# Mixture-of-experts tower: the first slot's weights go to the other buffer, the expert table runs during the inverse, and the tail is reordered

**Profile.** The page is one execution under the profiler, slowest core; times in us unless marked ns, Lnnn a source line. Parts: engine busy times, 40 slices in busy tenths (PEclk is TensorE's granted clock), DMA queues, the critical chain, the costliest instruction groups (busy, mean ns, idle before and its releaser), DMA issues.

```text
span 474.5 us, 9042 instructions
## 1 busy us (share of the span) xinstructions
PE 439.3 (93%) x3414; PEld 399.2 (84%) x3414; DVE 352.5 (74%) x486; ACT 313.4 (66%) x578; POOL 234.1 (49%) x162
## 2 busy tenths in 40 slices
PE   2889999987799999999999999999999999999993
PEld 1766557433799999999999999999999999999993
DVE  4853965730899679788778888878888888767887
ACT  6863223333974478687867868786876878675492
POOL 3021799740000436486967858686785867231000
PEclk9999999998799999999999999999999999999998
DMA  8354421111000497478657757865775777115505
GB/s 285 101 158 145 158 125 44 46 44 44 1 2 2 147 363 278 165 257 305 238 214 258 275 200 242 302 233 207 286 244 200 273 268 259 46 42 179 189 1 177
DMA packets 28209, 83.08 MB, mean 175 GB/s; under 512 B 3509, under 2 KB 18430, under 8 KB 21382
## 3 DMA queue, kind: packets, MB, share of 16 engines
q1 hardware_dynamic: 23990, 71.49, 43.3%
q0 software_dynamic: 3744, 10.23, 5.9%
q10 hardware_dynamic: 432, 0.79, 0.6%
HBM read 72.78 MB, written 9.31 MB: 173 GB/s over the span
## 4 chain that ended last, share of the span: by engine, by line
PE 64%; DVE 7%; issue 1%; ACT 1%; POOL 1%; DVEq 0%; ACTq 0%; POOLq 0%
PE psum L1101 30%; PE psum L1086 25%; PE psum L1079 4%; PE psum L1081 3%; PE psum L1115 2%; DVE h_lo L1200 1%; POOL h_hi L904 1%; DVE hrow L1399 1%; DVE stats L1383 1%; DVE w_lo L1251 1%; DVE w_lo L1176 0%; DVE w_lo L1171 0%; ACT scratch L969 0%; DVE x_split L1186 0%; ACT L1037 0%
## 5 line engine op out<-in xcount | busy, mean ns | idle before, releaser
L1086 PE MATMUL psum<-x_split,w_hi 128*128 128x256 f32 x736 | 120.8, 287 | 6.8 <-DVE w_lo L1251 3.0
L1101 PE MATMUL psum<-w_hi,h_hi 128*128 128x256 f32 x440 | 126.7, 288 | 0.3 <-DVE h_lo L1200 0.3
L1101 PE MATMUL psum<-w_lo,h_hi 128*128 128x256 f32 x440 | 124.5, 283 | 0.0
L1101 PE MATMUL psum<-w_hi,h_lo 128*128 128x256 f32 x440 | 124.5, 283 | 0.0
L1086 PEld LDWEIGHTS psum<-x_split,w_hi 128*128 128x128 f32 x736 | 102.9, 195 | 8.5 <-DVE w_lo L1171 5.0
L910 POOL DMA_INDIRECT xs<-rows_d,sources x39 | 60.1, 1541 | 56.0 <-DVE sources L1348 38.8
L1200 DVE TENSOR_TENSOR h_lo<-scratch,h_hi 128x1024 fp32r<-128x1024 f32 (+1 forms) x64 | 68.2, 1069 | 25.8 <-POOL h_hi L904 19.9
L1101 PEld LDWEIGHTS psum<-w_hi,h_hi 128*128 128x128 f32 x440 | 84.4, 192 | 0.4 <-issue 0.4
L1101 PEld LDWEIGHTS psum<-w_lo,h_hi 128*128 128x128 f32 x440 | 84.5, 192 | 0.0
L1101 PEld LDWEIGHTS psum<-w_hi,h_lo 128*128 128x128 f32 x440 | 84.4, 192 | 0.0
L917 POOL DMA_INDIRECT ys_d<-y,places x39 | 71.0, 1821 | 16.4 <-DVE y L1216 8.2
(11 more groups left out here) (198 smaller groups left out, 754.3 us busy)
## 6 DMA issues: line engine op xcount, KB each, us to landing
raw<-in_W_dram SPq DMA_DIRECT2D x26, 1024.0 KB, 5.3
odd<-in_W_dram SPq DMA_DIRECT2D x26, 1024.0 KB, 5.1
image<-in_x_dram SPq DMA_DIRECT2D x6, 768.0 KB, 7.2
rows_d<-hrow SPq DMA_DIRECT2D x4, 512.0 KB, 2.9
raw<-ys_d SPq DMA_DIRECT2D x8, 256.0 KB, 4.3
odd<-ys_d SPq DMA_DIRECT2D x8, 256.0 KB, 6.4
image<-in_x_dram SPq DMA_DIRECT2D x4, 384.0 KB, 6.6
b_rows<-in_b_dram SPq DMA_DIRECT2D x1, 1152.0 KB
```

The costliest lines, as they stand in the source:

```text
L1086: mm = pe.matmul(to, w[:, wpar, c, i], x_split[:, par, part, c, :], start=(n == 0 and c == 0), stop=(n == 2 and c == 1))
L1101: mm = pe.matmul(RB[:, 0:M] if last and j else G2[par][:, j * M:(j + 1) * M], h[:, par, ic, j * P:(j + 1) * P], w[:, wpar, ic, :], start=( ...
```

**Timings so far.**

- time, median of 3 runs: 479.15 us (477.42 to 479.25)
- profiled execution: time / span: 476.34 / 474.5 us
- TensorE busy: 439.3 us, 93% of the span
- VectorE busy: 352.5 us, 74%
- ScalarE busy: 313.4 us, 66%
- GpSimd busy: 234.1 us, 49%
- mean granted TensorE clock: 0.986 of full speed
- chain that ended last: TensorE 64%, VectorE 7%, ScalarE 1%, GpSimd 1%

**Task.**

```python
edge = abs(conv(gray(x), scharr)).sum(1) / 2             # (8, 256, 256)
h = layernorm(edge + longconv(edge) + edge * D)
xf = h.reshape(-1, 256)                                  # 2048 tokens
gates = softmax(relu(xf @ Wr1 + br1) @ Wr2 + br2)        # 8 experts
tg, ti = top_k(gates, 2); tg = softmax(tg / 2)
out = silu(xf @ Ws1 + bs1) @ Ws2 + bs2                   # shared expert, 256 -> 1024 -> 256
for e in range(8):
    y = silu(xf @ We1[e] + be1[e]) @ We2[e] + be2[e]
    out = out + sum(tg * (ti == e))[:, None] * y
return layernorm(h + out)
```

**Patch.** The first slot's weights (version 1) go into the buffers that held the shared expert's, and the second slot's (version 2) into `odd`; all later versions alternate from there. The expert table is computed ahead of the wait for the inverse instead of behind the sources of the gather, and the remainders of unit 2's hidden values (`h1l(2, ...)`) move from ahead of that wait to behind the sources. In the tail, `mix(3)`, the moments of tiles 4 to 7, `mix(7)`, `mix(4)` and the last two remainders change places with their neighbours, `scale(0)` stands one remainder later, and the last batch of two tiles becomes two batches of one.

```diff
+    def raw_of(v):
+        return (v + 1) % 2 if v else 0
+    def raw_loads(v):
+        return 16 * (v // 2 + 2) if v % 2 else 16 * max(v // 2, 1)
...
-        BATCHES = ((0, 4), (4, 6), (6, 7), (7, 8))
+        BATCHES = ((0, 8), (8, 12), (12, 14), (14, 15), (15, 16))
...
             def load_w1(v, e):          # load_w2 alike, with s_w2l and raw2
-                if v >= 2:
+                if v == 1:
+                    sp.wait_ge(s_w1l, 1)
+                elif v == 2:
+                    sp.wait_ge(s_inverse, 1)
+                else:
                     sp.wait_ge(s_w1l, v - 1)
-                else:
-                    sp.wait_ge(s_inverse, 1)
-                sp.dma_start(raw1[v % 2], A["W1"][e]).then_inc(s_raw1[v % 2], 16)
+                sp.dma_start(raw1[raw_of(v)], A["W1"][e]).then_inc(s_raw1[raw_of(v)], 16)
...
             deviation(3)                # ScalarE
+            deviation(4)
...
-            h1l(2, 0)
-            h1l(2, 1)
-            dve.wait_ge(keep["s_rows_d"], 16 * PAIRS)
-            give(0)
-            dve.wait_ge(s_inverse, 1)
-            (8 small operations: places and sources)
             (13 small operations: the expert table)
             dve.tensor_copy(slot_e[:], slot_f[:]).then_inc(s_pos, 1)
+            dve.wait_ge(keep["s_rows_d"], 16 * PAIRS)
+            give(0)
+            dve.wait_ge(s_inverse, 1)
+            (8 small operations: places and sources)
+            h1l(2, 0)
+            h1l(2, 1)
             give(1)
...
             mix(1)
             give(LAST)
             mix(2)
+            mix(3)
             h1l(LAST + 2, 0)
-            mix(3)
             h1l(LAST + 2, 1)
-            moments(0, 1, 2, 3)
+            moments(*range(0, 8))
             give(LAST + 1)
-            moments(4, 5, 6, 7)
             mix(6)
+            mix(7)
             h1l(UNITS - 1, 0)
-            mix(7)
+            mix(4)
+            h1l(UNITS - 1, 1)
             scale(0)
-            h1l(UNITS - 1, 1)
-            mix(4)
             dve.wait_ge(s_y, LAST + 2)
             mix(5)
             moments(8, 9, 10, 11)
...
             scale(3)
             normalise(3)
+            scale(4)
+            normalise(4)
```

More of the change, by code:

```diff
@@ L849, in load_w1, with load_w2 @@
             def load_w1(v, e):
-                if v >= 2:
-                    sp.wait_ge(s_w1l, v - 1)
-                else:
-                    sp.wait_ge(s_inverse, 1)
-                sp.dma_start(raw1[v % 2], A["W1"][e]).then_inc(s_raw1[v % 2], 16)
-            def load_w2(v, e):
-                if v >= 2:
+                if v == 1:
[3 more added lines that the diff above has]
+                else:
+                    sp.wait_ge(s_w1l, v - 1)
+                sp.dma_start(raw1[raw_of(v)], A["W1"][e]).then_inc(s_raw1[raw_of(v)], 16)
+            def load_w2(v, e):
+                if v == 1:
+                    sp.wait_ge(s_w2l, 1)
+                elif v == 2:
+                    sp.wait_ge(s_inverse, 1)
+                else:
                     sp.wait_ge(s_w2l, v - 1)
-                else:
-                    sp.wait_ge(s_inverse, 1)
-                sp.dma_start(raw2[v % 2], A["W2"][e]).then_inc(s_raw2[v % 2], 16)
+                sp.dma_start(raw2[raw_of(v)], A["W2"][e]).then_inc(s_raw2[raw_of(v)], 16)
             sp.wait_ge(s_pos, 1)
@@ L881, in store @@
             def store(t0, t1):
-                sp.dma_start(out[t0 // 2:t1 // 2].rearrange("b (h p) m -> p (b h) m", p=P), acc[:, t0:t1, :]
+                sp.dma_start(out.rearrange("b (h p) m -> p (b h) m", p=P)[:, t0:t1, :], acc[:, t0:t1, :]
                              ).then_inc(s_out, 16)
-            for n, (b0, b1) in enumerate(BATCHES):
+            for n, (t0, t1) in enumerate(BATCHES):
                 if n < ACT_BATCHES:
@@ L889, in _ @@
                     sp.wait_ge(s_done, n - ACT_BATCHES + 1)
-                store(2 * b0, 2 * b1)
+                store(t0, t1)
             sp.wait_ge(s_out, 16 * len(BATCHES))
@@ L936, in w1h @@
             def w1h(v):
-                act.wait_ge(s_raw1[v % 2], 16 * (v // 2) + 16)
+                act.wait_ge(s_raw1[raw_of(v)], raw_loads(v))
                 if v >= 2:
                     act.wait_ge(s_g1, PAIRS1 * (v + FIRST - 2))
-                act.activation(w1_hi[:, v % 2], raw1[v % 2], ACT.Copy).then_inc(s_w1h, 1)
+                act.activation(w1_hi[:, v % 2], raw1[raw_of(v)], ACT.Copy).then_inc(s_w1h, 1)
             def w2h(v):
-                act.wait_ge(s_raw2[v % 2], 16 * (v // 2) + 16)
+                act.wait_ge(s_raw2[raw_of(v)], raw_loads(v))
                 if v >= 2:
                     act.wait_ge(s_g2, v + FIRST - 2)
-                act.activation(w2_hi[:, v % 2], raw2[v % 2], ACT.Copy).then_inc(s_w2h, 1)
+                act.activation(w2_hi[:, v % 2], raw2[raw_of(v)], ACT.Copy).then_inc(s_w2h, 1)
             def xh(u):
@@ L1034, in deviation @@
             def deviation(n):
-                t0, t1 = (2 * b for b in BATCHES[n])
+                t0, t1 = BATCHES[n]
                 act.wait_ge(s_mv, t1)
@@ L1040, in normalise @@
                 act.wait_ge(s_shift, n + 1)
-                for t in range(2 * BATCHES[n][0], 2 * BATCHES[n][1]):
+                for t in range(*BATCHES[n]):
                     ins = act.activation(acc[:, t, :], acc[:, t, :], ACT.Identity, bias=shift[:, t:t + 1],
@@ L1170, in w1l @@
                 dve.wait_ge(s_w1h, v + 1)
-                dve.tensor_tensor(w1_lo[:, v % 2], raw1[v % 2], w1_hi[:, v % 2].bitcast(F32), ALU.subtract
+                dve.tensor_tensor(w1_lo[:, v % 2], raw1[raw_of(v)], w1_hi[:, v % 2].bitcast(F32), ALU.subtract
                                   ).then_inc(s_w1l, 1)
@@ L1175, in w2l @@
                 dve.wait_ge(s_w2h, v + 1)
-                dve.tensor_tensor(w2_lo[:, v % 2], raw2[v % 2], w2_hi[:, v % 2].bitcast(F32), ALU.subtract
+                dve.tensor_tensor(w2_lo[:, v % 2], raw2[raw_of(v)], w2_hi[:, v % 2].bitcast(F32), ALU.subtract
                                   ).then_inc(s_w2l, 1)
@@ L1364, in _ @@
             dve.tensor_copy(slot_e[:], slot_f[:]).then_inc(s_pos, 1)
+            dve.wait_ge(keep["s_rows_d"], 16 * PAIRS)
+            give(0)
+            dve.wait_ge(s_inverse, 1)
+            held_row, held_tile = (RB[:, INVERSE + i * SLOT_TILES:INVERSE + (i + 1) * SLOT_TILES] for i in range(2))
+            issue(dve.tensor_scalar(place_f[:], held_tile, 1.0, float(DUMP - P), ALU.is_ge, ALU.mult))
+            step(dve.tensor_scalar(wrap_f[:], held_tile, float(P), None, ALU.mult))
+            step(dve.tensor_tensor(wrap_f[:], wrap_f[:], held_row, ALU.add))
+            issue(dve.tensor_tensor(place_f[:], place_f[:], wrap_f[:], ALU.add))
+            step(dve.tensor_scalar(source_f[:], wrap_f[:], -float(P), 0.0, ALU.add, ALU.max))
+            issue(dve.tensor_scalar(wrap_f[:], source_f[:], float(TOKENS), -float(TOKENS), ALU.is_ge, ALU.mult))
+            step(dve.tensor_tensor(places[:], place_f[:], EMPTY, ALU.max))
+            dve.tensor_tensor(sources[:], source_f[:], wrap_f[:], ALU.add).then_inc(s_source, 1)
+            h1l(2, 0)
+            h1l(2, 1)
             give(1)
```

**After the run.** Change in run time: -1.1%.

The changed kernel took 472.54 us (median of 4 runs, 472.37 to 472.68) beside 478.54 us for the kernel before (4 runs): ratio 0.9887, 95% interval 0.9869 to 0.9905, 6.0 us faster. The two profiled executions lie closer together: 476.34 us before, shorter than all four of those runs, and 472.68 us after, 3.7 us apart. Where the rest of the 6.0 us lies is part of what follows.

A forecast was written before the change was run, and what follows sets the result against it. TensorE was taken to bound the kernel where the expert slots begin, VectorE the end. First slots 0.7 us (1.2 less 0.5) plus tail 2.2 us gave 2.9 us: 479.15 becomes 476.3 us, range 474.0 to 478.8.

The forecast's parts named there:

- 2.2 us for the first: Tail: 2.8 us of VectorE waits filled, less about 0.4 us waiting for TensorE and about 0.2 us for the divided batch.
- 0.7 us for the second: First expert slots: 1.2 us of TensorE waits removed, less 0.5 us for the later gather; should arrive whole.
- The two waits of TensorE at the first slots: Before the first and second slots' first products: TensorE stopped 0.52 and 0.69 us; both should go, 1.2 us.
- The gather behind the weight loads: First slot: row indices about 0.4 us later, gather sharing DMA engines with weight loads; 0.5 us taken back.
- The case for a slower kernel: First slot: gather 4 us later behind four weight loads holds TensorE, 481.0 us; slower by over 0.5% given 0.09.
- What was said of the buffer: First slot: its loads are issued before the inverse has ended, so both TensorE waits, 1.2 us, should go.
- The fill of the tail: Tail: VectorE's waits of 1.24 and 1.56 us filled, 2.8 us, about 0.4 us lost again waiting for TensorE.
- The divided last batch: Tail's end: repeated reciprocal and shift add about 0.2 us, which a store of half the size hardly pays back.

The follow-up runs named there:

- the second comparison: The changed kernel once more, nothing further changed, beside the kernel before on the same chip: 472.83 us (4 runs) against 478.19 us (8 runs), ratio 0.9881.

**Why the prediction had the direction right and the size wrong.**

**The main cause.** The forecast was 476.3 us, 2.9 us faster, with a lower bound of 474.0; measured were 472.54 us, 6.0 us faster than 478.54. The traces show 4.54 us of it in two independent parts. The larger is the tail: the stretch from TensorE's last product to the end is 2.93 us shorter, 2.5 us of it because VectorE's waits were filled and it no longer lags behind TensorE, the rest because the last batch was divided. The smaller is the stretch from the inverse (the 32 small products of TensorE that list each slot's rows) to the last product, 1.61 us shorter, because the weights of the first expert slots are loaded earlier and TensorE no longer waits there. With the tail's changes alone the stretch behind the last product fell from 7.66 to 4.68 us; with the expert table (which expert's weights each slot loads) computed earlier and nothing else, the stretch from the inverse fell from 312.66 to 310.96 us. The forecast had 2.2 us for the first and 0.7 us for the second. With 4.54 us in their place it would have been 474.6 us, inside its range; the 1.5 us that are left are taken up at the end of this part.

**The two waits of TensorE at the first slots were read too small.** They were priced at 0.52 and 0.69 us, the "issue" pieces on the chain of waits. TensorE's own timeline of the kernel before shows more, first at the first slot, then at the second:

```profile
170.15 0.28 PE L1101 MATMUL psum<-w_hi,h_lo 128*128 128x256 f32 x1
170.95 0.71 PE L1086 MATMUL psum<-x_split,w_hi 128*128 128x256 f32 x4 [0.52 <-issue]
...
179.97 0.28 PE L1101 MATMUL psum<-w_hi,h_lo 128*128 128x256 f32 x1
181.16 0.59 PE L1086 MATMUL psum<-x_split,w_hi 128*128 128x256 f32 x3 [0.91 <-DVE w_lo L1171]
```

Products follow one another 0.12 us apart here, so 170.95 - 170.15 - 0.12 = 0.68 us were lost at the first slot and 181.16 - 179.97 - 0.12 = 1.07 us at the second. In the changed kernel both are zero: 1.75 us, not 1.2. A piece of the chain is only what is left of a wait: it begins behind the 0.28 us of the last product, and at the second slot only where VectorE's weight remainder, to which the chain had gone over, ended (180.47 us). Nor did that remainder come last, as the forecast had it. The kernel then waits for the remainder of the slot's tokens, which ended at 170.85 us at the first slot and at 181.06 us at the second; the products began 0.10 us behind it both times.

**The gather behind the weight loads was charged too much.** 0.5 us were taken back because the row indices come later (0.4 us was the guess) and the gather of the slot's tokens then shares the DMA engines with the loads. Counted from the inverse's start the indices came 0.11 us later. The gather's median landing stayed at 7.1 us, though the quickest transfer took 5.9 us instead of 4.3, and TensorE waited 0.3 us for it; the first transposes of gathered tokens start 13.00 us behind the inverse's start instead of 12.78, 0.22 us later. The case for a slower kernel, a gather 4 us later, did not come. 1.75 - 0.22 is 1.53 us, close to the 1.61 us found; between two traces of one kernel the stretch differs by 0.2 to 0.3 us.

**What was said of the buffer was wrong.** The forecast had the first slot's loads issued before the inverse ends. They were issued at 157.15 us, behind the inverse's last product, which started at 156.3 us, and it was the table that they waited for. The end of the table and the first load in the changed kernel:

```profile
155.93 0.18 DVE L1362 CAST slot_e<-slot_f 128x24 int32<-128x24 f32 x1
...
157.15 0.37 SPq L864 DMA_DIRECT2D raw<-in_W_dram  x1
```

The load left 1.04 us behind the table's end, as in the kernel before (159.81 and 160.85 us). With the old buffers and the earlier table alone the first load left at 156.93 us and the kernel took 476.1 us; with the new buffers as well it left at 156.94 us and the kernel took 475.9 us. What counts is that the table no longer stands behind the wait for the inverse and behind the gather's sources: counted from the inverse's start the loads left at 2.0 us instead of 6.7.

**How the earlier loads reach the second slot's wait** can be read off VectorE and GpSimd. VectorE's timeline before (the first slot's remainders: of its weights, of its tokens, of its second weights, of its hidden values; then those of the second slot's weights and tokens), and GpSimd's two casts:

```profile
167.96 2.29 DVE L1171 TENSOR_TENSOR w_lo<-odd,w_hi 128x2048 fp32r<-128x2048 f32 x1 [3.51 <-ACT w_hi L940]
170.17 0.68 DVE L1186 TENSOR_TENSOR x_split<-psum,x_split 128x512 fp32r<-128x512 f32 x1
...
173.69 2.28 DVE L1176 TENSOR_TENSOR w_lo<-odd,w_hi 128x2048 fp32r<-128x2048 f32 x1
177.03 1.22 DVE L1200 TENSOR_TENSOR h_lo<-scratch,h_hi 128x1024 fp32r<-128x1024 f32 x1 [1.06 <-POOL h_hi L904]
178.18 2.28 DVE L1171 TENSOR_TENSOR w_lo<-raw,w_hi 128x2048 fp32r<-128x2048 f32 x1
180.38 0.68 DVE L1186 TENSOR_TENSOR x_split<-psum,x_split 128x512 fp32r<-128x512 f32 x1
...
173.68 3.32 POOL L904 CAST h_hi<-scratch 128x512 fp32r<-128x512 f32 x2 [4.91 <-ACT scratch L969]
```

The same timelines after:

```profile
166.86 2.29 DVE L1184 TENSOR_TENSOR w_lo<-raw,w_hi 128x2048 fp32r<-128x2048 f32 x1 [0.36 <-ACT w_hi L952]
169.50 0.69 DVE L1199 TENSOR_TENSOR x_split<-psum,x_split 128x512 fp32r<-128x512 f32 x1 [0.35 <-ACT x_split L968]
...
173.04 2.28 DVE L1189 TENSOR_TENSOR w_lo<-raw,w_hi 128x2048 fp32r<-128x2048 f32 x1
176.38 1.23 DVE L1213 TENSOR_TENSOR h_lo<-scratch,h_hi 128x1024 fp32r<-128x1024 f32 x1 [1.07 <-POOL h_hi L916]
177.53 2.29 DVE L1184 TENSOR_TENSOR w_lo<-odd,w_hi 128x2048 fp32r<-128x2048 f32 x1
179.73 0.68 DVE L1199 TENSOR_TENSOR x_split<-psum,x_split 128x512 fp32r<-128x512 f32 x1
...
174.15 2.21 POOL L916 CAST h_hi<-scratch 128x512 fp32r<-128x512 f32 x2 [4.15 <-ACT scratch L981]
```

VectorE's idle time of 3.51 us, in which it had waited for the first slot's weights, is down to 0.36 us. Counted from the inverse's start, the remainder of the first slot's tokens starts at 15.99 us before and at 14.38 us after, 1.6 us sooner, and the second slot's first products follow at 26.98 and 25.43 us. GpSimd's casts stand between, and VectorE waits for them (1.06 and 1.07 us): they end 1.03 us behind VectorE's remainder before (177.00 against 175.97) and 1.04 us behind it after (176.36 against 175.32), whenever they began: by their records 0.01 us ahead of that remainder before, 1.11 us behind its start after. The Trainium skill states in "SBUF — State Buffer", section "SBUF: two separate sides", that a VectorE operation with two inputs from SBUF and a GpSimd operation that reads SBUF take a shared pair of ports by an exclusive lock and the loser is blocked; the two traces agree, with casts that end 1.03 and 1.04 us behind VectorE's remainder.

**The fill of the tail was right.** The new order puts work that stood behind VectorE's two waits into them. The forecast had 2.8 us of VectorE's idle time filled and 0.4 us of it lost to TensorE's end, 2.4 us. VectorE's last sum stood 2.54 us behind the last product's end before (469.38 against 466.84) and 0.04 us after (466.21 against 466.17): 2.5 us. VectorE waits 0.45 us there, as foreseen.

**The divided last batch had the wrong sign.** The last two tiles are normalised and stored one by one; this was charged with 0.2 us for a second reciprocal and shift and a store that "hardly pays". With the last batch put back whole in the changed kernel, the stretch behind the last product grew from 4.71 to 5.19 us. The extra reciprocal and shift, those of the first of the two tiles, stand where VectorE waits 0.36 us for the square root of an undivided batch, so the arithmetic is 0.1 us shorter, not longer; and the time from the last normalisation to the end falls from 2.55 to 2.18 us, with the last two stores (128 KB) landing in a median of 1.7 us where stores of 256 KB took one of 2.7. That is 0.7 us between forecast (0.2 lost) and measurement (0.48 won), nearly the whole error of the tail.

**What stays open.** The 6.0 us of the medians are 1.5 us more than the two stretches give, and these 1.5 us took the time below the forecast's range. The start of the inverse, which follows TensorE's own products and no step that was changed, wandered from 154.18 to 157.03 us in eight traces, and it moves a whole run: the changed kernel took 474.2 us with it at 156.90 and 472.68 us with it at 155.12. Two traced executions with nearly the same start, 477.23 us before (155.28) and 472.68 us changed (155.12), are 4.55 us apart. The forecast started from a median of 479.15 us and had no term for this wandering, though the execution that it read took 476.34 us. A set of four runs takes what it gets of that: the kernel before had medians of 478.54, 478.19, 477.87 and 477.52 us in four sets, and the second comparison, 5.4 us, has an interval (4.1 to 7.4 us) that holds 4.54. That the starts of the longer runs before were later was seen in no trace of that kernel, so it is likely but not shown that the wandering made the 1.5 us, and a small further effect of the change is not excluded; nothing in the two stretches shows one.

**What to carry to other kernels.**

Price a wait by the waiting engine's own timeline, start to start less the usual distance, and not by the piece of "issue" that the chain leaves over; and look in the program for every event that the engine waits for, since the view names one of them and not always the last. When a change joins several edits, ask of each which event really comes last: a buffer that is free sooner is worth nothing while the index that names the load is later. A last batch cut in two can be cheaper even with doubled small steps, if the extra reciprocal and shift fall into the wait for a square root and the last store is half as long.

**What was not expected of the hardware.**

Identical instructions ahead of the change ran at granted clocks that differ from execution to execution: from 100 to 105 us the mean was 1.00 in five of the eight traces and 0.76 to 0.79 in the three whose inverse started at 156.9 us or later. The clock has two levels, 1.2 and 2.4 GHz, so a part of that stretch ran at the lower one; TensorE had been busy for 8.14 and 8.15 of the 10 us before it in the two traces of the changed kernel, with the clock at 1.00. GpSimd's two casts of 128 x 512 took 3.32 us together where VectorE's two-input remainder ran beside them for 2.29 us, and 2.21 us where it did for 1.17 us: 1.03 and 1.04 us more than that each time.
